# Down products of two mixture layers and the values of the masked attention as bf16 products in three parts, and one list of 48 units in the shared-expert stage

## The diff under test

- In the token-choice layer the hidden values are split: ScalarE copies them to bf16 (high), VectorE subtracts (low), and TensorE makes the down product of each tile from six bf16 products and two for the bias, where there were three f32 ones.
- The values of blocks 1 and 2 are made from three bf16 products per segment. The context parts are copied on the chip by six DMAs. Four of the weight matrices join the weights that are split on the chip in the first attention (2048 more columns, 12 stages as before).
- In `pe_prep` of block 1, 32 small f32 products per key and query bias become two, and TensorE makes products into a spare bank after each head, and 24 more behind the values.
- The shared-expert stage is one list of 48 units: hidden products run two units ahead of the down product, the router and the choice of experts of the next batch move inside the batch before it, and each unit's product is split by ScalarE (high) and GpSimd (low) ahead of a down product of three bf16 products per tile.

```diff
-FW = {"f0": 8 + 256, ..., "f3": 16 + 2048}
+FW = {"f0": 8 + 256, ..., "f3": 16 + 2048, "x": 2 * 128 + 256 + 512 + 1024}
...
         def pe_keep_clock(pe, n):
             for _ in range(n):
-                nc.tensor.matmul(bank(3), ones[:, 0:128], ones[:], start=True, stop=True)
+                nc.tensor.matmul(bank(4), ones[:, 0:128], ones[:], start=True, stop=True)
...
+        def pe_values3(o, l, b, seg):
+            w, off, h0, h1, at = seg
+            ph, pl = [part[:, 3 * KC * b + off:3 * KC * b + off + 128] for part in ctxP3]
+            vh, vl_ = [fw("x", 128 * (l - 1) + 8 * h0, 8 * (h1 - h0), part) for part in (fh, fl)]
+            nc.tensor.matmul(o, ph, vh, start=True, stop=False)
+            nc.tensor.matmul(o, ph, vl_, start=False, stop=False)
+            return nc.tensor.matmul(o, pl, vh, start=False, stop=True)
...
         def pe_prep(pe, l):
                 for i in range(2):
-                    for h in range(16):
-                        last = nc.tensor.matmul(bank(7, 1, off=16 * i + h), gw[0:8, 1 - i, h, :], bkq[:, i, h:h + 1],
-                                                start=True, stop=True)
+                    last = nc.tensor.matmul(bank(7, 16, off=16 * i), wqk[:, 128 * i:128 * i + 128], bdiag[:, 16 * i:16 * i + 16],
+                                            start=True, stop=True)
...
                 nc.tensor.matmul(o, Gl[:, h, :], kh[:], start=False, stop=True).then_inc(R["mp"], 1)
+                if l == 1:
+                    if h == 0:
+                        pe.wait_ge(r0["ch"], 14)
+                    pe_keep_clock(pe, 4)
...
-                    for w, off, h0, h1, at in SEGS:
-                        last = nc.tensor.matmul(bank(5 + b // 2, 8 * (h1 - h0), off=8 * NSEG * (b % 2) + 8 * at),
-                                                ctxP[:, 3 * KC * b + off:3 * KC * b + off + 128], wv[:, 8 * h0:8 * h1],
-                                                start=True, stop=True)
+                    for seg in SEGS:
+                        last = pe_values3(bank(5 + b // 2, 8 * (seg[3] - seg[2]), off=8 * NSEG * (b % 2) + 8 * seg[4]), 1, b, seg)
...
         def pe_f0(pe):
             pe_prep(pe, 1)
+            pe_keep_clock(pe, 24)
             pe.wait_ge(r0["sel"], 1)
...
             def down(b):
-                pe.wait_ge(r0d["hs"], 2 * b + 2)
+                pe.wait_ge(hid["lo"], b + 1)
...
-                        nc.tensor.matmul(o, hs0[b % 2][:, g, 128 * q:128 * q + 128], pwv("w2_0")[:, 128 * g:128 * g + 128],
-                                         start=g == 0, stop=False)
-                    last = nc.tensor.matmul(o, self_[:, 128 * q:128 * q + 128], b2s[:, b, :], start=False, stop=True)
+                        kh, kl_ = [part[b][:, g, 128 * q:128 * q + 128] for part in (kept_h, kept_l)]
+                        wh, wl = [fw("x", 256 + 128 * g, 128, part) for part in (fh, fl)]
+                        nc.tensor.matmul(o, kh, wh, start=g == 0, stop=False)
+                        nc.tensor.matmul(o, kh, wl, start=False, stop=False)
+                        nc.tensor.matmul(o, kl_, wh, start=False, stop=False)
+                    nc.tensor.matmul(o, selb[:, 128 * q:128 * q + 128], b2s[:, 0, b, :], start=False, stop=False)
+                    last = nc.tensor.matmul(o, selb[:, 128 * q:128 * q + 128], b2s[:, 1, b, :], start=False, stop=True)
...
         def pe_f1(pe):
+            def down(g):
+                pe.wait_ge(hid["lo"], B + g + 1)
...
+                for q in range(QT):
+                    ...
+                    nc.tensor.matmul(o, ph, wh, start=True, stop=False)
+                    nc.tensor.matmul(o, ph, wl, start=False, stop=False)
+                    last = nc.tensor.matmul(o, pl, wh, start=False, stop=True)
+                last.then_inc(s["xo"], 1)
+            pe_router(pe, 1, 0)
+            hidden(0)
+            hidden(1)
+            for g in range(G1):
+                b, u = divmod(g, UN1)
+                if g + 2 < G1:
+                    hidden(g + 2)
+                if g in STEPS2:
+                    pe_prep_step(pe, 2, STEPS2[g])
+                down(g)
...
+                if u == 9 and b < B - 1:
+                    pe_router(pe, 1, b + 1)
...
+            def high(g):                                     # ScalarE, behind the Silu of unit g + 1
+                act.wait_ge(s["aa"], g + 1)
...
+                nc.scalar.activation(prod1_h[g % 2], prod1[g % 2], ACT.Copy).then_inc(hid["hi"], 1)
...
         def pool_f1(pool):
+            for g in range(G1):
+                pool.wait_ge(hid["hi"], B + g + 1)
+                nc.gpsimd.tensor_tensor(prod1_l[g % 2], prod1[g % 2], prod1_h[g % 2], ALU.subtract).then_inc(hid["lo"], 1)
...
         def dve_f1(dve):
+            for g in range(G1):
+                product(g)
+                if g >= 2:
+                    add(g - 2)
+                ...
+                if u == 11 and b < B - 1:
+                    choose(b + 1)
...
-                    if i == 1:
-                        pe_keep_clock(pe, 6)
```

More of the change, by code:

```diff
@@ L43 @@
 NROWC = _at
-FW = {"f0": 8 + 256, "f1": 8 + 1024 + 2048, "f2": 8 + 9 * 512, "f3": 16 + 2048}
+FW = {"f0": 8 + 256, "f1": 8 + 1024 + 2048, "f2": 8 + 9 * 512, "f3": 16 + 2048, "x": 2 * 128 + 256 + 512 + 1024}
 FOFF = {"f0": 0, "f1": FW["f0"], "f2": FW["f0"] + FW["f1"], "f3": FW["f0"] + FW["f1"] + FW["f2"]}
+FOFF["x"] = FOFF["f3"] + FW["f3"]
 NFW = sum(FW.values())
@@ L52 @@
 _at = 0
-for _n, _w in (("wv0", 512), ("wv1", 128), ("wv2", 128), ("wv3", 1024), ("wo0", 512), ("wo1", 128), ("wo2", 128), ("wo3", 1024),
-               ("w2_0", 256), ("sw3", 512), ("w3", 1024), ("w2_2", 1152)):
+for _n, _w in (("wv0", 512), ("wv3", 1024), ("wo0", 512), ("wo1", 128), ("wo2", 128), ("wo3", 1024),
+               ("w2_2", 1152)):
     PW[_n] = (_at, _w)
@@ L156, in build @@
         VBh, VBl = [V[:, 450 * i:450 * i + 450].bitcast(BF16).rearrange("p (b s d) -> p b s d", b=B, d=9) for i in range(2)]
-        ctxP = V[:, 900:900 + B * 3 * KC]
+        ctxP3 = [V[:, o:o + B * 3 * KC // 2].bitcast(BF16) for o in (900, 1362)]
         seld = V[:, 1860:2476].bitcast(BF16)
@@ L175, in build @@
         b2c = sb("b2c", [9, 128])
-        b2s = sb("b2s", [32, B, 128])
+        b2s = sb("b2s", [32, 2, B, 128], BF16)
+        b2raw = work[0:32, 4096:4608].rearrange("p (b d) -> p b d", b=B)
         bits = sb("bits", [32, 32], I32)
         expd = sb("expd", [32, B, 2, 128], BF16)
-        in_x = sem("in_x")
+        x_dma = sem("x_dma")
         in_c = sem("in_c")
         in_w = sem("in_w")
-        in_mask = sem("in_mask")
         in_pw = sem("in_pw")
-        out_s = sem("out_s")
         const = sem("const")
@@ L245, in dve_stats @@
             elif m["i"] == 0:
-                dve.wait_ge(in_x, 16)
+                dve.wait_ge(x_dma, 16)
             else:
@@ L345, in sp_prep @@
                 sp.wait_ge(L[0]["pv"], B * 40)
-                sp.dma_start(ctxP, A["ctxP"]).then_inc(m1["cp"], 16)
+                sp.dma_start(wqb, A["wqk"]).then_inc(R["gld"], 16)
+                sp.wait_ge(c0["xh"], 1)
+                sp.wait_ge(c0["xl"], 2)
+                for part, src in zip(ctxP3, (ch, cl)):
+                    for r in range(3):
+                        sp.dma_start(part.rearrange("p (b r k) -> p b r k", b=B, r=3)[:, :, r, :],
+                                     src[:].rearrange("p (b k) -> p b k", b=B)).then_inc(m1["cp"], 16)
                 sp.dma_start(negm, A["maskT"]).then_inc(m1["in_"], 16)
@@ L356, in sp_prep @@
                 sp.dma_start(seld, A["selD"]).then_inc(m1["cp"], 16)
+        GLD = [16, 48, 64, 80]
+        wqb = V[:, 3756:4044]
+        wqk, bdiag = wqb[:, 0:256], wqb[:, 256:288]
+        def pe_values3(o, l, b, seg):
[5 more added lines that the diff above has]
+            return nc.tensor.matmul(o, pl, vh, start=False, stop=True)
         def pe_prep(pe, l):
             kh, kl = keys_parts(l)
-            pe.wait_ge(R["gld"], 16 * (l + 1))
+            pe.wait_ge(R["gld"], GLD[l])
             J = DIM[l]
@@ L446, in pe_prep_step @@
                 for w, off, h0, h1, at in SEGS:
-                    last = nc.tensor.matmul(bank(4, 8 * (h1 - h0), off=8 * at), ctxP[:, 3 * KC * b + off:3 * KC * b + off + 128],
-                                            pwv("wv2")[:, 8 * h0:8 * h1], start=True, stop=True)
+                    last = pe_values3(bank(4, 8 * (h1 - h0), off=8 * at), 2, b, (w, off, h0, h1, at))
                 last.then_inc(R["vp"], 1)
@@ L789, in pe_dense @@
             pe.wait_ge(R["vm"], l + 1)
-            pe.wait_ge(m1["cp"], 16 * (l + 1))
+            pe.wait_ge(m1["cp"], 16 * (l + 6))
             if l == 1:
@@ L1483, in pool_attn0 @@
             pool_gate_keys(pool, norm_of(0, 1))
+            pool.wait_ge(in_c, 16 * 11)
+            nc.gpsimd.tensor_copy(b2s[:, 0], b2raw).then_inc(const, 1)
+            pool.wait_ge(const, 7)
```

(217 more changed lines are left out.)

7 lines of the change are left out of this document (3 added, 4 removed).

## The computation

```python
def _L0_ffn_ref(x, w_gate_w, w_gate_b, W1, b1, W2, b2):      # token-choice layer, 8 experts of 32
    gate_scores = jax.nn.softmax(x @ w_gate_w + w_gate_b, axis=-1)
    ...
    _, seq_ids = jax.lax.top_k(route_eb, K)                  # 256 of 512 tokens per expert and batch
    ...
    h = jax.nn.gelu(jnp.einsum('ebkd,edh->ebkh', xg, W1) + b1[:, None, None, :], approximate=False)
    o = jnp.einsum('ebkh,ehd->ebkd', h, W2) + b2[:, None, None, :]
    ...                                                      # scattered back to the tokens

def _L1_xattn_ref(q, k, v, mask, ...):                       # 16 heads of 8, masked; L2 is alike, no mask
    vh = _split_heads(v @ Wv.T + bv)
    ...
    weights = jax.nn.softmax(logits, axis=-1)
    attn = jnp.einsum('bhqk,bhkd->bhqd', weights, vh)

def _L1_ffn_ref(x, w12, w3, shared_w1, shared_w2, shared_w3, router_w, expert_bias):
    shared = jax.nn.silu(xf @ shared_w1.T) * (xf @ shared_w2.T) @ shared_w3.T     # hidden 512
    scores = jax.nn.sigmoid(xf @ router_w.T)
    ...
    gates = scores * mask                                    # top 2 of 8
    h1, h2 = jnp.split(jnp.einsum('td,edh->teh', xf, w12), 2, axis=-1)
    h = jax.nn.silu(h1) * h2 * gates[:, :, None]
    routed = jnp.einsum('teh,edh->td', h, w3)
    return (shared + routed).reshape(b, s, d)
```

## The kernel as it stood

| | before |
|---|---|
| time, median of three runs (lowest to highest) | 1390.79 us (1387.93 to 1393.49) |
| the profiled execution: time, span | 1394.15 us, 1392.4 us |
| TensorE matmul busy | 1138.7 us (82%) |
| VectorE, ScalarE, GpSimd busy | 860.3, 711.7, 638.8 us |
| chain that ended last, by engine | PE 58%, DVE 21%, POOL 10%, ACT 5% |
| TensorE clock, mean of the span | 0.894 |

### One profiled run, no edit

One profiled execution on the slowest core, in us unless ns is written; L12 is line 12 of the kernel. 1 busy time (PEld: TensorE's weight loads), 2 busy tenths in 40 slices (PEclk: granted clock), 3 DMA queues, 4 the chain that ended last, 5 costly groups with the idle time before them and its releaser, 6 DMA issues.

```text
span 1392.4 us, 25240 instructions
## 1 busy us (share of the span) xinstructions
PE 1138.7 (82%) x9597; PEld 740.5 (53%) x9714; DVE 860.3 (62%) x2249; ACT 711.7 (51%) x1438; POOL 638.8 (46%) x642
## 2 busy tenths in 40 slices
PE   4478979989987799988799977668887969888766
PEld 2235555655655475544566744335554536656666
DVE  3666666777447823454577755447788765564498
ACT  2246756757763401444454424446866745555355
POOL 1235565656763451445322225433545554554356
PEclk9689999999995557999899989869999979999888
DMA  5000000000000100000000000000000000000000
GB/s 181 0 1 14 26 13 14 14 26 14 26 11 22 39 0 0 2 1 1 14 1 1 1 0 1 1 17 15 1 1 1 1 1 1 1 2 1 1 9 25
DMA packets 6180, 17.60 MB, mean 13 GB/s; under 512 B 1836, under 2 KB 2434, under 8 KB 5724
## 3 DMA queue, kind: packets, MB, share of 16 engines
q1 hardware_dynamic: 6060, 15.98, 3.8%
HBM read 14.85 MB, written 1.05 MB: 11 GB/s over the span
## 4 chain that ended last, share of the span: by engine, by line
PE 58%; DVE 21%; POOL 10%; ACT 5%; issue 5%; SPq 1%; DMA 0%; POOLq 0%; another core or an unknown queue 0%; DVEq 0%; ACTq 0%
POOL P L1006 4%; DVE xn L266 3%; PE ps L970 3%; DVE mx L728 3%; PE ps L1801 3%; PE ps L1958 2%; PE ps L1948 2%; PE ps L1949 2%; DVE mx L1164 2%; PE ps L1947 2%; PE ps L1227 2%; PE ps L1155 2%; POOL rstd L282 2%; PE ps L1229 2%; PE ps L1228 2%
## 5 line engine op out<-in xcount | busy, mean ns | idle before, releaser
L1006 POOL TENSOR_TENSOR P<-P 128x512 bf16<-128x512 f32 (+1 forms) x304 | 351.9, 1173 | 326.5 <-ACT P L991 325.3
L988 ACT ACTIVATE P<-ps 128x512 bf16<-128x512 f32 (+1 forms) x272 | 161.9, 595 | 95.3 <-PE ps L1229 32.1
L991 ACT ACTIVATE P<-ps 128x512 f32<-128x512 f32 (+1 forms) x272 | 161.8, 595 | 31.5 <-POOL P L1006 31.5
L1164 DVE TENSOR_REDUCE mx<-ps 128x1 f32<-128x589 f32 x128 | 97.1, 767 | 78.7 <-PE ps L1158 76.9
L728 DVE TENSOR_REDUCE mx<-ps 128x6 f32<-128x462 f32 x144 | 79.9, 581 | 75.1 <-PE ps L714 38.3
L266 DVE TENSOR_SCALAR xn<-x,mv,rstd 128x128 f32<-128x128 f32 x128 | 70.4, 611 | 28.9 <-POOL rstd L282 28.8
L2157 POOL TENSOR_SCALAR work<-work 128x512 f32<-128x512 f32 x36 | 35.0, 971 | 96.1 <-DVE work L2115 96.1
L1155 PE MATMUL ps<-work,xh 128*128 128x512 bf16 x123 | 50.1, 411 | 20.9 <-DVE mx L1164 10.6
L2195 PE MATMUL ps<-fh,xh 128*128 128x128 bf16 x256 | 50.2, 235 | 15.8 <-DVE x L2324 12.8
L2038 ACT ACTIVATE work<-ps,cols 128x512 f32<-128x512 f32 x72 | 47.4, 688 | 21.2 <-PE ps L1949 20.7
L825 PE MATMUL ps<-V,P 128*128 128x27 bf16 (+2 forms) x320 | 32.5, 175 | 30.4 <-POOL P L1006 30.2
(11 more groups left out here) (426 smaller groups left out, 3781.7 us busy)
## 6 DMA issues: line engine op xcount, KB each, us to landing
work<-in_fw SPq DMA_DIRECT2D x12, 418.0 KB, 3.2
pw<-in_pw SPq DMA_DIRECT2D x1, 3264.0 KB, 12.4
attn<-in_selB SPq DMA_DIRECT2D x4, 308.0 KB, 3.7
x<-in_x SPq DMA_DIRECT2D x1, 1024.0 KB, 4.8
attn<-in_g SPq DMA_DIRECT2D x1, 1024.0 KB
out_x<-x SPq DMA_DIRECT2D x4, 256.0 KB, 2.1
attn<-in_g SPq DMA_DIRECT2D x1, 512.0 KB
V<-in_ctxP SPq DMA_DIRECT2D x1, 462.0 KB, 4.9
```

The source lines that it names most:

```text
L988: nc.scalar.activation(Ph[n % 3][0:rows, :], src, ACT.Exp, **kw)
L991: nc.scalar.activation(Pf[n % 2][0:rows, :], src, ACT.Exp, **kw).then_inc(s["ex"], 1)
L1006: nc.gpsimd.tensor_tensor(Pl[n % 3][0:rows, :], Pf[n % 2][0:rows, :], Ph[n % 3][0:rows, :], ALU.subtract).then_inc(s["pl"], 1)
L1164: nc.vector.tensor_reduce(mx[:, q, h:h + 1], ps[:, p:p + 512 + KC], AX, ALU.max).then_inc(L[0]["mx"], 1)
```

## Measured

Slower: a run takes 0.57% more time than it did.

The change made the kernel slower: 1399.82 us, the median of 16 runs (1396.2 to 1403.84), against 1391.63 us before (16 runs, 1386.42 to 1396.01). The ratio is 1.0057 with a 95% interval of 1.0044 to 1.0069.

What follows compares the result with a forecast made beforehand. TensorE was taken to bound the token-choice layer (at half clock, VectorE pacing after the change) and nearly fill the shared-expert stage; 27 + 10 - 2 + 2 - 3 = 34 us gave 1356 us, 8 in 10 within 1338 to 1376.

Steps and rivals of the forecast that it cites:

- The stage's gain: Shared-expert stage: half of 21 us from down products and batch boundaries counted, less 2 to 3 us at the list's end.
- two units of lead just cover: Shared-expert stage: new ScalarE copy and GpSimd subtraction, about 1.16 us per unit, just fit within the two-unit lead.
- The strongest way to a slower time: Longer ScalarE and GpSimd path stalls every unit 0.6 us (29 us); half-clock spare products eat first gain: about 1400 us.
- A chance of 3% for slower: Whole kernel: probability 0.03 of slower, against 0.93 for faster by over 0.5% and 0.04 for within 0.5%.
- The down products and the batch boundaries: Shared-expert stage on TensorE: bf16 down products save 12 us at most, three batch boundaries some 9 us; half counted.
- The values of block 2: Values of block 2: the change gives 2 us.
- The token-choice layer: Bias products removed, bf16 values and down products; VectorE's selection then sets the pace, ending near 505 us: 25 to 30 us gained.
- 17 us from the selection to the end of the layer: Token-choice layer: after selection, two products, a subtraction and an add per batch, about 17 us to the layer's end.
- The added splitting in the first attention: First attention, GpSimd on the chain: four extra weight-splitting subtractions of 1.16 us, 3 us lost.

## Afterwards

### Why the prediction was wrong

I forecast 1356 us, 34 us faster; the kernel became 8 us slower (1399.8 us). The main cause is one misplaced step: the preparation of the next attention, made between the units of the shared-expert stage, kept its old place in ScalarE's and GpSimd's queues when TensorE's lead went from one unit to two. With those steps moved one unit later on both engines, and nothing else changed, the stage takes 130.0 us instead of 157.4 and the kernel 1372.0 us instead of 1399.8 (ratio to before 0.985).

- **The stage's gain, put at 10 us less 2 at its end: it lost 20.5 us** (136.9 to 157.4 us). The step that failed was "two units of lead just cover" the new ScalarE copy and GpSimd subtraction. I compared durations of the units with the lead and left the preparation steps, which stand in the same queues in every second unit, out of the sum. ScalarE came to such a step, waited for TensorE to make it (63.7 us in all over 24 steps), and only then made the next Silu, the copy, and so on to the subtraction and the down product: 5.67 us for two units, where they took 4.76 us before. The lengths of copy and subtraction were not the trouble; with the order mended they take the same time.
- **The strongest way to a slower time** was named as a stall of 0.6 us in every unit from the longer path, with the gain of the token-choice layer eaten up, for about 1400 us. A stall came, 0.43 us a unit on average (20.5 us over 48 units), but from the order of the queues, not the length of the path, and the gain of the token-choice layer stayed in part; that 1400 us is what was measured is luck. A chance of 3% for slower was far too little: a lead changed on one engine with work left in place on two others could be read from the diff.
- **The down products and the batch boundaries**, put at 12 and 9 us of TensorE time, half of it to be gained: twelve bf16 products take 0.68 us, as forecast (0.66), in place of 0.91 us. Yet with the steps in order the list takes 130.0 us, and with the stage put back to batches and f32 down products it takes 131.6 us. Two units are about 0.5 us shorter in many places, as the down products would have it, but up to 1.1 us longer in others, and from the eleventh unit of a batch to the first of the next pass 6.2 to 6.4 us in place of 6.9, so the boundaries gave next to nothing of their 9 us. What took their place in the mended list was not tested.
- **The values of block 2**, put at 2 us: 5.3 us, the stage of before against the stage put back with only those values changed. Each of the four steps that make them fell from 2.30 to 0.90 us.
- **The token-choice layer**, put at 25 to 30 us: 16.6 us from the turned routes to the first scores (102.1 to 85.5 us). The mechanism was right: keys and values were ready early, made in good part at the full clock (1.00 from 445 to 465 us), and VectorE's selection set the pace. Two terms were off. I took the selection's length as fixed, but it grew from 50 to 62 us, because GpSimd's last products, which used to run after it, now run beside it, its other products follow each other more closely, and each holds up VectorE's two-input operations. And I put 17 us from the selection to the end of the layer, where 23.5 us passed to the first scores, which follow the last down product at once: TensorE had idled until the selection ended, and its down products then ran at half clock (0.50), with TensorE full from 495 to 515 us. What a full clock would have given there was not run.
- **The added splitting in the first attention**, put at 3 us lost: not seen. The routes are ready at 427.6 to 433.4 us in the kernels with the change and at 434.1 us in the trace of before; the traces differ among themselves by more than the term.

With the stage put back alone the kernel takes 1372.2 us, 20 us under before, so the token-choice part and the values did pay; the list cost all of it and 8 us more. With the order mended the whole change gains about 20 us too, and not the 34 I put: the list then costs nothing, but adds nothing either.

### What to carry to other kernels

When the lead of a pipeline grows on one engine, every other piece of work that crosses engines in the same list moves with it, on all of them: an engine that meets such a step before its producer has made it holds up everything behind it. Moving the step on ScalarE alone made things worse (1414.2 us against 1399.8), on GpSimd alone it changed nothing that the times can tell (1398.8 us), and on both it gave 27.8 us. Compare the order of the queues, not only durations with the lead: a kernel whose fullest engine is busy 32 us less can still be slower. And a preparation that is made to finish early lands beside work it used to follow; look at what it shares with that work.

### What the runs showed of the hardware

In the loop of the token selection, VectorE operations with two inputs in SBUF waited while GpSimd ran a two-input operation of its own, however small they were: one on 32 by 1 numbers that takes 0.15 us alone took up to 2.19 us beside GpSimd products of 2.25 us, and ended when one of these ended, while operations with one tensor input in the same loop kept their 0.73 and 0.20 us. The Trainium skill has this contention in SBUF — State Buffer, section "Who interferes with whom": "A DVE instruction with two SBUF inputs contends with a GpSimd instruction that reads SBUF". The traces here agree, with the 2.19 us, and with the 1.08 us that is the longest once the longest products are moved behind the selection.
